# Group 6's closing normalisation in one piece, ScalarE scaling all of it, group 3's store moved behind the last loads, and GpSimd's sends regrouped in fours

**Trace summary.** One profiled execution on the slowest core, in us unless ns is written; L12 is line 12 of the kernel. 1 busy time (PEld: TensorE's weight loads), 2 busy tenths in 40 slices (PEclk: granted clock), 3 DMA queues, 4 the chain that ended last, 5 costly groups with the idle time before them and its releaser, 6 DMA issues.

```text
span 331.6 us, 7733 instructions
## 1 busy us (share of the span) xinstructions
PE 308.0 (93%) x2162; PEld 276.1 (83%) x2162; DVE 260.3 (78%) x1084; ACT 193.1 (58%) x438; POOL 198.8 (60%) x239
## 2 busy tenths in 40 slices
PE   2889799999999999999999999999999999999980
PEld 1456588789888888788999999999999999998870
DVE  0895889856988898775899877777799889987892
ACT  1034688746565464546366555566665688688561
POOL 5039671865774738465457544447675866867870
PEclk9979999999999999999999999999999999999996
DMA  6986430221382212342267644448998978976873
GB/s 207 386 281 218 133 111 18 77 92 50 92 235 68 84 48 85 119 147 84 82 209 227 188 133 130 136 131 199 245 216 212 231 202 204 246 217 180 289 251 126
DMA packets 31383, 54.63 MB, mean 165 GB/s; under 512 B 4880, under 2 KB 22544, under 8 KB 31344
## 3 DMA queue, kind: packets, MB, share of 16 engines
q1 hardware_dynamic: 23136, 29.82, 29.1%
q0 software_dynamic: 8208, 24.32, 26.1%
HBM read 29.73 MB, written 24.40 MB: 163 GB/s over the span
## 4 chain that ended last, share of the span: by engine, by line
PE 49%; POOL 14%; DVE 12%; DMA 8%; ACT 7%; issue 5%; SPq 2%; DVEq 0%; ACTq 0%; POOLq 0%
PE bank L1157 20%; PE bank L1191 12%; POOL rows_in L602 8%; PE bank L1123 4%; DMA stage<-ws_t 4%; PE bank L1063 3%; DMA rows_in<-x,slot 3%; PE bank L1039 3%; ACT x L756 3%; PE bank L1171 2%; POOL w1lo L559 2%; POOL rough L580 2%; DVE mix L1511 2%; PE bank L1017 2%; DVE htlo L1517 1%
## 5 line engine op out<-in xcount | busy, mean ns | idle before, releaser
L671 POOL DMA_INDIRECT rows_out<-stage,place x71 | 69.2, 974 | 46.7 <-ACT stage L857 33.0
L602 POOL DMA_INDIRECT rows_in<-x,slot x64 | 64.7, 1011 | 48.1 <-DVE slot L1423 27.6
L1157 PE MATMUL bank<-w1hi,bx 128*128 x284 | 64.0, 347 | 0.0
L1157 PEld LDWEIGHTS bank<-w1hi,bx 128*128 128x128 f32 x284 | 48.3, 188 | 0.6 <-issue 0.6
L835 ACT ACTIVATE stage<-bank 128x384 f32<-128x384 f32 (+1 forms) x36 | 17.5, 487 | 36.5 <-PE bank L1157 36.4
L1157 PE MATMUL bank<-w1lo,bx 128*128 x142 | 36.3, 336 | 0.0
L857 ACT ACTIVATE stage<-bank,weight 128x256 f32<-128x256 f32 x71 | 29.9, 470 | 10.4 <-PE bank L1191 8.9
L1532 DVE TENSOR_TENSOR bx<-bank,bx 128x512 fp32r<-128x512 f32 (+1 forms) x36 | 24.5, 684 | 13.7 <-ACT bx L776 13.3
L1039 PE MATMUL bank<-xthi,ws1hi 128*128 128x512 f32 x96 | 31.3, 407 | 0.6 <-DVE mix L1511 0.3
L1039 PE MATMUL bank<-xtlo,ws1hi 128*128 128x512 f32 x96 | 29.9, 393 | 0.0
L1039 PE MATMUL bank<-xthi,ws1lo 128*128 128x512 f32 x96 | 29.9, 392 | 0.0
(11 more groups left out here) (257 smaller groups left out, 856.8 us busy)
## 6 DMA issues: line engine op xcount, KB each, us to landing
stage<-rows_in SPq DMA_DIRECT2D x71, 133.0 KB, 2.6
xs<-rows_out POOLq DMA_DIRECT2D x12, 512.0 KB, 6.3
xs<-x SPq DMA_DIRECT2D x8, 512.0 KB, 8.6
out<-xs SPq DMA_DIRECT2D x7, 512.0 KB, 4.7
stage<-w_t SPq DMA_DIRECT2D x8, 384.0 KB, 4.3
rows_in<-clear SPq DMA_DIRECT2D x16, 133.0 KB
rows_out<-stage,place POOLq DMA_INDIRECT x71
stage<-w_t SPq DMA_DIRECT2D x2, 512.0 KB, 3.9
```

The source lines that it names most:

```text
L602: pool.indirect_dma_start(rows_in[0:E * CAP, :], bass.IndirectOffsetOnAxis(slot[:, q * G + t, k:k + 1], 0), x2[q % 2][:, t, :], None).then ...
L671: pool.indirect_dma_start(rows_out[:, :], bass.IndirectOffsetOnAxis(place[:, 2 * j + b:2 * j + b + 1], 0), by[j % 4][:, b * C:(b + 1) * C] ...
L1157: mm = pe.matmul(bank_h[j % 2][:, b, 0:F], bx[j % 2][:, (2 * b + k) * P:(2 * b + k + 1) * P], w[:, bass.ds(e, 1), k, :], start=(a == 0), s ...
```

**Timings so far.**

| what | value |
|---|---|
| time, median of 3 runs | 333.29 us (333.24 to 334.01) |
| the profiled execution | 333.44 us, span in the profile 331.6 us |
| PE busy | 308.0 us, 93% of the span |
| DVE busy | 260.3 us, 78% |
| ACT busy | 193.1 us, 58% |
| POOL busy | 198.8 us, 60% |
| 71 sends of results, POOL | 69.2 us busy, 974 ns each |
| 64 sends of routed rows, POOL | 64.7 us busy, 1011 ns each |
| DMA | 54.63 MB, mean 165 GB/s |

**Task.**

```python
qkv = jnp.einsum('bnc,dc->bnd', x, w_qkv)
q, k, v = qkv[..., :c], qkv[..., c:2 * c], qkv[..., 2 * c:]
agent = jnp.einsum('bnc,c->bn', q, w_conv1)
agent_attn = softmax(jnp.einsum('bn,bnc->bc', agent * scale, k))
agent_v = softmax(jnp.einsum('bc,bnc->bn', agent_attn, v))
agent_v = jnp.einsum('bn,bnc->bc', agent_v, v)
att = softmax(agent[:, :, None])* agent_v[:, None, :]
x = layernorm(x + att)                       # 2 x 2048 tokens of 256 channels
scores = softmax(x @ gate_w.T)               # 8 experts, the top 2 taken
top_vals, top_idx = top_k(scores, 2)
h = x @ W1[e].T;  y, g = split(h, 2)         # for the chosen experts, hidden size 192
z = sum over the two of weight * ((y * silu(g)) @ W2[e].T)
z = z + gated_mlp(x, Ws1, Ws2)               # shared expert, hidden size 384
out = layernorm(x + z)
```

**Change tried.** Group 6 (tiles 24 to 27) had two root calculations of two tiles each on GpSimd, and GpSimd scaled the last two of its tiles; now there is one calculation of four tiles, ScalarE prepares the negative mean, and ScalarE scales all four. VectorE takes the second half of group 6's statistics one operation earlier, ahead of `hidden_lo(LAST, 2)`. SyncE issues group 3's store behind the last loads, not ahead of them. On GpSimd the last group's third tile is sent when the rows of pair 3 are transposed (before: when the first pair's results were ready), its fourth tile behind the first pair's results, and the results of pairs 2 to 11 are sent two pairs (four sends) at a time.

```diff
-        NEWTONS = [(0, 2 * G), (2 * G, 4 * G), (4 * G, 5 * G), (5 * G, 6 * G), (6 * G, 6 * G + 2),
-                   (6 * G + 2, 7 * G), (7 * G, NT)]
+        NEWTONS = [(0, 2 * G), (2 * G, 4 * G), (4 * G, 5 * G), (5 * G, 6 * G), (6 * G, 7 * G), (7 * G, NT)]
...
-            store_groups(range(4))
+            store_groups(range(3))
...
             load_last(2, closed_pairs(HALF))
             load_last(3, PAIRS)
-            store_groups([4, 5])
-            sp.wait_ge(s_fin, 2 * (NG - 2) + 1)
-            sp.wait_ge(s_pfin, 1)
-            store(NT - 2 * G, G)
-            sp.wait_ge(s_fin, 2 * (NG - 1))
+            store_groups([3, 4, 5, 6])
+            sp.wait_ge(s_fin, 2 * NG - 1)
             sp.wait_ge(s_last, 1)
             store(NT - G, 2)
...
                 elif q < LAST:
                     pool.wait_ge(s_zev[0], q + 1)
                 else:
-                    pool.wait_ge(s_byev, results_signalled(1))
-                for t in range(2, G):
+                    pool.wait_ge(s_bxp, 4)
+                for t in range(2, G if q < LAST else G - 1):
                     scatter(q, t)
...
+            BY_TWO = range(2, 12, 2)
...
                 pool.wait_ge(s_p, done + 4)
+                if n > HIDDEN:
+                    pool.wait_ge(s_minus, 1)
+                    pool.tensor_tensor(shift, shift, fine, ALU.mult).then_inc(s_pshift, 1)
+                    return
...
+                if j == 1:
+                    pool.wait_ge(s_byev, results_signalled(2))
+                    scatter(LAST, G - 1)
                 if j < BY_BLOCK:
-                    pool.wait_ge(s_byev, results_signalled(j + 1))
+                    pool.wait_ge(s_byev, results_signalled(j + 2 if j in BY_TWO else j + 1))
...
-            for n in (HIDDEN, HIDDEN + 1, HIDDEN + 2):
+            for n in (HIDDEN, HIDDEN + 1):
                 rough_rstd2(n)
                 scale_and_shift(n)
-
-            pool.wait_ge(s_pshift, 3)
-            for t in range(NT - G - 2, NT - G):
-                ins = pool.tensor_scalar(xs[:, t, :], xs[:, t, :], ln2[3][:, t:t + 1], ln2[4][:, t:t + 1], ALU.mult, ALU.add)
-            ins.then_inc(s_pfin, 1)
...
             finish_tiles(halves(5, 1))
+            act.wait_ge(s_var, stat_at(6, 1))
+            act.activation(ln2[4][:, 6 * G:7 * G], mv[:, 6 * G:7 * G, 0], ACT.Copy, scale=-1.0).then_inc(s_minus, 1)
             act.preload_act_table(ACT.Sqrt)
             finish_tiles(halves(6, 0))
-            deviations(len(NEWTONS) - 1)
+            finish_tiles(halves(6, 1))
+            deviations(5)
...
             give(1, [1])
+            statistics(6, 1)
             hidden_lo(LAST, 2)
-            statistics(6, 1)
             give(2, [1])
```

More of the change, by code:

```diff
@@ L288, in post_norm_layer @@
         s_shift = sem("ln2_shift")
-        s_pfin = sem("ln2_pool_ready")
+        s_minus = sem("ln2_minus_mean")
         s_fin, s_out, s_tick = sem("ln2_ready"), sem("out_stored"), sem("wait_taken")
@@ L633, in rough_rstd2 @@
                 tiles = slice(first, last)
-                pool.wait_ge(s_var, stat_at((last - 1) // G, (last - 1) % G // 2))
+                pool.wait_ge(s_var, stat_at(last // G - 1, 1))
                 pool.tensor_scalar(ln2[0][:, tiles], mv[:, tiles, 1], EPS, None, ALU.add).then_inc(s_vare, 1)
```

**Estimate beforehand.** TensorE was taken to bound the expert pairs, and the last group's chain through TensorE, VectorE and the last store the end: 333.29 + 0.65 (TensorE's wait) - 0.15 is about 333.8 us, range 333.0 to 334.7 us.

**After the run.** The edit hardly moved the run time (-0.45%).

The changed kernel takes 332.23 us (median of 32 executions, 330.64 to 334.63), the kernel before 334.01 us beside it (32 executions, 332.33 to 334.73). The ratio is 0.9955, with a 95% interval of 0.9942 to 0.9968: about 1.5 us faster (1.1 to 1.9 us). The forecast was 0.5 us slower, with a range of 333.0 to 334.7 us.

The account below looks back on a forecast made before the run.

Parts of the forecast that it names:

- the chain at the end: Last group's shared expert, eight TensorE matmuls, VectorE's add at 321.98 us, statistics, root, scaling and last store end the program.
- beside this chain: Group 6's work at the end was placed off the chain through TensorE, VectorE and the last store.
- The sends in fours: GpSimd's regrouped sends in the expert pairs have nothing to shorten, as TensorE is busy throughout 182 to 305 us.
- The swap on VectorE: Statistics ahead of the last hidden chunk's low part make TensorE wait, moving its end and everything behind by some 0.65 us.
- a way to a larger loss: At the end on ScalarE, group 6's scaling might hold back the last group's square root; no size or separate chance given.
- Group 6's store: Near the end it gets free sooner, ScalarE ending near 323.2 us against GpSimd's 323.88 us; worth 0 to 0.2 us.
- The last loads: With group 3's store moved they land about 1 us earlier, but TensorE did not wait for them, so nothing gained.
- The strongest way to the other side: More TensorE slack at the swap, with earlier loads and freed store counting in full: 332.9 us; no separate chance given.

Follow-up runs that it names:

- The end's part of the change alone: Changed kernel with the old sends and group 3's store ahead of the last loads put back: 331.15 us against 333.82 us for the kernel before, ratio 0.9919.
- the rest alone: Kernel before with only the regrouped sends and group 3's store behind the last loads: 334.39 us against 333.82 us, ratio 1.0013.

**Why the prediction was wrong.**

**The main cause.** The forecast was 333.8 us, a loss of 0.5 us; the change saved 1.5 us (ratio 0.9955, 0.9942 to 0.9968). The kernel before ended when GpSimd's closing drain ended, the DRAIN instruction that closes its queue. That drain ended 7.5 us behind GpSimd's last operation, at 331.4 us, while SyncE was done with the last store at 328.4 us. The change takes the scaling of two tiles from GpSimd and makes one root calculation of two, and GpSimd ends 2.0 us sooner, counted from the last transposes of the expert pairs. With 2.74 us of further work put behind GpSimd's last operation, for which no engine waits, the kernel before took 2.9 us more (ratio 1.0086, 1.0056 to 1.0117). With all of GpSimd's work on group 6 taken away it took 2.2 us less (0.9933, 0.9904 to 0.9963) and ended on SyncE.

**The step that failed** was that the chain at the end runs through TensorE, VectorE and the last store, and that group 6 is "beside this chain". Up to the last store's landing the chain is right. But the end of the program was not the landing of that store; it is the last of all engines' ends, and the trace before showed it: SyncE waited 3.2 us behind its own last transfer for another queue. That wait was put down to TensorE's queue; TensorE's drain, from 319.9 us and 2.0 us long, had ended at 321.9 us, so it was another's, GpSimd's. The chain of waits ended at VectorE's last operation and did not show it.

**The sends in fours**, said to have nothing to shorten: right. Together with the moved store, and without the rest, they gave a ratio of 1.0013 (0.9986 to 1.0039). That they cost nothing is not shown; see what stays open.

**The swap on VectorE**, said to cost TensorE's end 0.65 us: the size was right (counted from the last transposes of the expert pairs, VectorE's last add starts 0.65 us later in the changed kernel with the swap than without it), but in the kernel before this path was 3.0 us from deciding the time. On the path that did decide, the swap is a gain: GpSimd gets its statistics 0.73 us sooner and ends 0.43 us sooner. Nor does the swap decide when the last store comes: counted from those transposes, VectorE's final scaling starts 0.5 us later than in the kernel before, with the swap or without it. Without it ScalarE, which now scales all of group 6, took the square root 0.7 us after its input was ready. This is what the prediction had named as a way to a larger loss, group 6's scaling holding back the square root; it happened, and it was hidden too. With the swap undone the ratio was 0.9976 (0.9955 to 0.9998), not surely different from 0.9955.

**Group 6's store**, said to be worth 0 to 0.2 us for coming sooner: the store did not come sooner at all. ScalarE was put down for an end near 323.2 us; it has to wait for GpSimd's shift and then scale four tiles, and ended 17.90 us behind the last transposes of the expert pairs, where GpSimd's scaling had ended 17.82 us behind them. And the wrong quantity was priced. What counted was not that store but GpSimd's own end. Moving those two tiles to ScalarE, and nothing else, gave a ratio of 0.9964 (0.9943 to 0.9985), 1.2 us, for the 1.25 us by which GpSimd ended sooner. The remaining 0.8 us of GpSimd's 2.0 us come from the swap (0.43 us) and, by difference, from the single root (about 0.35 us), each read from one trace: before, GpSimd was at the first root until 319.87 us, when the statistics for the second had been ready since 319.21 us.

**The last loads**, for which TensorE was said not to wait: true of the execution before that was read, not of its kind. Of the five kernels with group 3's store ahead of the loads, four showed TensorE waiting for them in the trace, for 0.24 (in its weight loads), 0.24, 0.91 and 1.14 us; the three with the store behind showed no such wait. In the kernel before, GpSimd's drain ended 3.0 us behind the last store, enough to hide such a wait. With the two longest of them (the change without its moved store and its new sends, and the scaling of two tiles moved to ScalarE alone) the last store was done just when GpSimd's drain ended or slightly later, so there the wait had begun to count. Moving the store takes that away; what it saves in time was not measured by itself.

**The strongest way to the other side** was given as more slack at the swap and a full gain from loads and store, 332.9 us. Neither was at work; GpSimd's end was not among the rivals.

**What stays open.** The end's part of the change alone measured 0.9919 (0.9896 to 0.9941), the whole change 0.9955, and the rest alone 1.0013. So the sends and the store may cost something, and it was not tried further. The traces give a hint on the sends. From group 7's routing logits to the last transposes of the expert pairs the five kernels with the old sends took 145.8 to 146.3 us; the three with the sends in fours took 145.9, 146.8 and 146.9 us. In the two long ones TensorE stopped near 242 us, for 0.2 us and for 0.2 and 0.3 us, once for routed rows that were still being loaded; in the other six it did not stop there. This agrees with a saving of 1.5 us where the end behind those transposes got 2.0 us shorter, but with one trace for each kernel it is not shown. In the changed kernel SyncE stood at its drain at 330.1 us and GpSimd's ended at 330.6 us, so no more than about 0.4 us is to be had from GpSimd alone.

**What to carry to other kernels.**

Read the ends of all engines, the closing drains included, before naming the chain that ends a program: in these kernels work on GpSimd near the end counted with 7.5 us behind it, though nobody waited for its result. Here it paid to give GpSimd's last operations to ScalarE, at the price of a longer way to the last store, until the two ended 0.4 us apart; behind that point the price should be paid in full, which no run here shows. A row of the waits that names an engine long idle is a hint that another one is meant.

**What the runs showed of the hardware.**

- GpSimd's closing drain ended 7.5 us behind its last operation in all eight traces, whether that operation ended at 315.90 us or at 327.56 us. The last indirect DMA had been sent 11.8 us ahead of the drain's end in one of them and 22.3 us in another, so it did not set that end. The other engines' drains ended with their last work: in the kernel before, TensorE's at 321.9 us, ScalarE's at 325.5 us and VectorE's at 326.0 us. What GpSimd does in that time no run shows; all these kernels send 135 indirect DMAs from it.
- A GpSimd operation on 128x4 values took 0.20 us or three times as much, with VectorE's work beside it. After the change:

```profile
314.80 0.69 DVE L1699 TENSOR_TENSOR xs<-xs,x 128x512 f32<-128x512 f32 x1
...
314.90 0.64 POOL L646 TENSOR_TENSOR ln2t<-ln2t 128x4 f32<-128x4 f32 x1
...
321.70 0.20 POOL L646 TENSOR_TENSOR ln2t<-ln2t 128x4 f32<-128x4 f32 x1
```

The long one ends at 315.54 us, just behind VectorE's add of two SBUF operands, which ends at 315.49 us. The Trainium skill, in "SBUF — State Buffer", section "SBUF: two separate sides", says that a port pair shared by VectorE and GpSimd is an exclusive lock: of a VectorE operation with two SBUF inputs and a GpSimd operation that reads SBUF, the one that starts first has it for the whole instruction. VectorE's add had started at 314.80 us, 0.10 us ahead of GpSimd's operation; the two durations agree with that.
